# Row scatters without a bound: padding slots get rows of their own in a graph network kernel

**Trace summary.** One profiled execution on the slowest core, in us unless ns is written; L12 is line 12 of the kernel. 1 busy time (PEld: TensorE's weight loads), 2 busy tenths in 40 slices (PEclk: granted clock), 3 DMA queues, 4 the chain that ended last, 5 costly groups with the idle time before them and its releaser, 6 DMA issues. The chain is left out here.

```text
span 13222.5 us, 229631 instructions
## 1 busy us (share of the span) xinstructions
PE 9062.6 (69%) x51429; PEld 6811.3 (52%) x51626; DVE 7779.7 (59%) x18397; ACT 4272.6 (32%) x14053; POOL 8516.9 (64%) x9167
## 2 busy tenths in 40 slices
PE   8666666555555589799999998777777775444444
PEld 7555555444344478655555555545545474333333
DVE  9877777444334467566565554477777734333334
ACT  0322222111111156455555554455555432000002
POOL 0677777777777744566666663377777704777775
PEclk9877777655555599899999999999899966555555
DMA  5333333222222289566666665222222311222224
GB/s 198 47 50 49 49 49 49 59 75 74 74 74 73 69 277 321 165 186 185 184 185 184 184 184 128 51 56 56 56 56 56 54 24 54 52 52 52 52 52 58
DMA packets 2004069, 1307.26 MB, mean 99 GB/s; under 512 B 1477267, under 2 KB 1755599, under 8 KB 2003970
## 3 DMA queue, kind: packets, MB, share of 16 engines
q1 hardware_dynamic: 1679682, 604.85, 19.7%
q0 software_dynamic: 324288, 701.18, 19.0%
HBM read 939.12 MB, written 372.83 MB: 99 GB/s over the span
## 5 line engine op out<-in xcount | busy, mean ns | idle before, releaser
L1114 POOL DMA_INDIRECT edge_fs<-tab_a,edge_ix x1664 | 1615.8, 971 | 1076.7 <-ACT edge_ix L1235 564.0
L2090 POOL DMA_INDIRECT edge_ys<-tab,edge_ix x1664 | 1583.2, 951 | 905.6 <-issue 507.0
L461 POOL DMA_INDIRECT records<-place_pl,place_place x1568 | 1609.1, 1026 | 838.1 <-issue 477.2
L638 POOL DMA_INDIRECT by_src<-send_row,send_pl x1664 | 1683.8, 1012 | 516.2 <-issue 507.1
L1636 POOL DMA_INDIRECT edge_sv<-tab,edge_ix x1664 | 1613.2, 969 | 550.4 <-issue 420.8
L2134 PE MATMUL edge_psA<-edge_ys,edge_oh 128*128 128x128 f32 x3328 | 861.4, 440 | 1262.6 <-DMA edge_ys<-tab,edge_ix 1245.0
L2134 PEld LDWEIGHTS edge_psA<-edge_ys,edge_oh 128*128 128x128 f32 x3328 | 741.1, 328 | 1383.0 <-issue 1199.9
L1751 PE MATMUL edge_psA<-edge_oh,edge_m 128*128 128x128 f32 x6656 | 952.0, 302 | 566.1 <-DVE edge_m L1732 565.6
L1751 PEld LDWEIGHTS edge_psA<-edge_oh,edge_m 128*128 128x128 f32 x6656 | 868.7, 211 | 635.0 <-DVE agg L1691 613.1
L1262 PE MATMUL edge_psH<-edge_fd,edge_ohT 128*128 128x256 f32 x3328 | 923.6, 400 | 191.4 <-issue 108.5
L731 PE MATMUL send_psX<-x_res,send_ohT 128*128 x3328 | 802.5, 417 | 294.8 <-DVE send_ohT L675 176.2
(11 more groups left out here) (356 smaller groups left out, 22374.7 us busy)
## 6 DMA issues: line engine op xcount, KB each, us to landing
edge_fd<-tab_b SPq DMA_DIRECT2D x1664, 128.0 KB
max_row<-by_src SPq DMA_DIRECT2D x392, 256.0 KB, 4.2
running<-max_back POOLq DMA_DIRECT2D x392, 256.0 KB
records<-count_tmpl SPq DMA_DIRECT2D x64, 858.0 KB, 20.2
send_pl<-records SPq DMA_DIRECT2D x416, 132.0 KB, 2.4
edge_pl<-records SPq DMA_DIRECT2D x832, 50.0 KB
place_pl<-in_edge_attr SPq DMA_DIRECT2D x390, 100.0 KB
by_src<-send_row,send_pl POOLq DMA_INDIRECT x1664, 2.3
```

Source lines behind the costliest of these rows:

```text
L461: pool.indirect_dma_start(S.records[:], bass.IndirectOffsetOnAxis(ap=place[b][:, k:k + 1], axis=0), pl[b][:, k, :], None, bounds_check=bou ...
L638: pool.indirect_dma_start(S.by_src[:], bass.IndirectOffsetOnAxis(ap=at, axis=0), row[b][:, k, :], None, bounds_check=bound, oob_is_err=Fal ...
L1114: pool.indirect_dma_start(rows[b % len(rows)][:, k, :], None, table[:], bass.IndirectOffsetOnAxis(ap=ix[b][:, k:k + 1], axis=0)).then_inc( ...
L2090: pool.indirect_dma_start(ys[b][:, k, :], None, table, bass.IndirectOffsetOnAxis(ap=ix[b][:, k:k + 1], axis=0)).then_inc(s_got[b], 16)
```

**Old kernel.**

| what | value |
|---|---|
| median of 3 runs | 13217.96 us (13217.54 to 13225.31) |
| profiled execution, its own time | 13224.11 us |
| its span in the trace | 13222.5 us |
| busy: PE, VectorE, ScalarE, GpSimd | 9062.6, 7779.7, 4272.6, 8516.9 us |
| stage place, 354 to 2470 us: PE, VectorE, ScalarE, GpSimd busy | 1309.18, 1627.98, 625.23, 1611.01 us |
| stage send, 2470 to 4700 us: PE, VectorE, ScalarE, GpSimd busy | 1185.82, 892.21, 268.17, 1693.57 us |
| granted TensorE clock in place and in send (1.00 is full) | 0.78, 0.57 |
| share of time of the DMA engines in place and in send | 0.31, 0.28 |

**Task.**

```python
edge_index = jnp.stack([src, dst])        # edges come sorted by dst
x = _layernorm(x + L0(x, src, dst, ...))  # L0: segment_max(x[dst], src), then a linear layer
x = _layernorm(x + L1(x, edge_index, edge_attr_50, ...))
x = _layernorm(x + L2(x, ..., edge_attr_4, edge_attr_8, ..., src, dst, node_type_4))
x = _layernorm(x + L3(x, edge_index, edge_type_2, ...))
```

**Change tried.** Both scatters lose their bound. The records tensor gets 8 x 128 rows behind the 128 x 1664 records, and the base table gives padding edges positions there (128 rows for each of the 8 columns of a pair of groups). The tensor of sorted rows gets 128 x 1664 rows behind the sorted ones, and the template of an empty slot carries the number of a row there that belongs to this slot alone. For that the template is no longer one constant tile of 26 slots stored 64 times: two tiles of 32 slots take turns, and before each of the 52 stores GpSimd writes the row numbers into the tile with an iota, when the tile's earlier store has landed.

```diff
@@ count_phase
-        tmpl = ph.sb("tmpl", [P, 26, PC])
+        RW = 32
+        NC = NT // RW
+        tmpl = ph.sbs("tmpl", 2, [P, RW, PC])
...
-            sp.wait_ge(s_tmpl, 4)
+            sp.wait_ge(s_tmpl, 5)
             rec = S.records.rearrange("(p j) c -> p j c", p=P)
-            with sp.Fori(0, NT // 26) as i:
-                sp.dma_start(rec[:, bass.ds(i * 26, 26), :], tmpl[:]).then_inc(s_fill, 16)
+            for i in range(NC):
+                sp.wait_ge(s_own, i + 1)
+                sp.dma_start(rec[:, i * RW:(i + 1) * RW, :], tmpl[i % 2][:]).then_inc(s_filled[i % 2], 16)
...
-            sp.wait_ge(s_fill, 16 * (NT // 26 + 1))
+            sp.wait_ge(s_fill, 16)
+            for k in range(2):
+                sp.wait_ge(s_filled[k], 16 * len(range(k, NC, 2)))
             sp.wait_ge(s_x, 32)
...
@@ count_phase, gpsimd
+            pool.wait_ge(s_tmpl, 5)
+            for i in range(NC):
+                wait(pool, s_filled[i % 2], 16 * (i // 2))
+                pool.iota(tmpl[i % 2][:].bitcast(I32)[:, :, C_SPOS:C_SPOS + 1], pattern=[[1, RW], [1, 1]],
+                          base=P * TE + i * RW, channel_multiplier=NT,
+                          allow_small_or_imprecise_dtypes=True).then_inc(s_own, 1)
@@ count_phase, vector
-            v.memset(tmpl[:], 0.0).then_inc(s_tmpl, 1)
-            v.memset(zx[:], 0.0).then_inc(s_tmpl, 1)
-            v.wait_ge(s_tmpl, 2)
-            v.memset(tmpl[:, :, C_DL:C_DL0 + 1], -1.0).then_inc(s_tmpl, 1)
-            v.memset(tmpl[:].bitcast(I32)[:, :, C_SPOS:C_SPOS + 1], FAR).then_inc(s_tmpl, 1)
+            for t in (zx, *tmpl):
+                v.memset(t[:], 0.0).then_inc(s_tmpl, 1)
+            v.wait_ge(s_tmpl, 3)
+            for t in tmpl:
+                v.memset(t[:, :, C_DL:C_DL0 + 1], -1.0).then_inc(s_tmpl, 1)
...
-            v.memset(S.base[:, :, NBLK:], FARPOS).then_inc(s_base, 1)
+            v.memset(S.base[:, 0:G, NBLK:], FARPOS).then_inc(s_base, 1)
+            for k in range(2 * G):
+                v.memset(S.base[:, G + k, NBLK:], float(P * NT + P * k))
...
@@ place_phase, gpsimd
-            bound = pool.to_reg(P * NT - 1)
...
-                    pool.indirect_dma_start(S.records[:], bass.IndirectOffsetOnAxis(ap=place[b][:, k:k + 1], axis=0),
-                                            pl[b][:, k, :], None, bounds_check=bound, oob_is_err=False
-                                            ).then_inc(s_sent[b], 16)
+                    pool.indirect_dma_start(S.placed[:], bass.IndirectOffsetOnAxis(ap=place[b][:, k:k + 1], axis=0),
+                                            pl[b][:, k, :], None).then_inc(s_sent[b], 16)
...
@@ send_phase, gpsimd
-            bound = pool.to_reg(P * TE - 1)
...
-                    pool.indirect_dma_start(S.by_src[:], bass.IndirectOffsetOnAxis(ap=at, axis=0),
-                                            row[b][:, k, :], None, bounds_check=bound, oob_is_err=False
-                                            ).then_inc(s_sent[b], 16)
+                    pool.indirect_dma_start(S.sent[:], bass.IndirectOffsetOnAxis(ap=at, axis=0),
+                                            row[b][:, k, :], None).then_inc(s_sent[b], 16)
...
@@ program
-        S.records = dram("records", (P * NT, PC))
-        S.by_src = dram("by_src", (P * TE, D))
+        S.placed = dram("records", (P * NT + 8 * P, PC))
+        S.records = S.placed[0:P * NT, :]
+        S.sent = dram("by_src", (P * TE + P * NT, D))
+        S.by_src = S.sent[0:P * TE, :]
```

More of the change, by code:

```diff
@@ L172, in count_phase @@
         s_oh, s_free = ph.sems("s_oh"), ph.sems("s_free")
+        s_own, s_filled = ph.sem("s_own"), ph.sems("s_filled", 2)
         s_spread, s_tot = ph.sem("s_spread"), ph.sem("s_tot")
```

**Predicted.** GpSimd's chain of indirect DMAs was taken to bound place and send. The sum was 13218 - 136 (scatters without bound) + 8 (added work) = 13090 us, range 13035 to 13145.

**Effect.** The kernel needs nearly the same time, 0.39% less.

The changed kernel takes 13165.25 us (median of 7 runs, 13157.02 to 13173.03) against 13216.84 us before (7 runs, 13207.16 to 13225.31): ratio 0.9961, 95% interval 0.995 to 0.9973. That is 52 us faster, where 128 us were forecast. The way is right, the size is not; 13165 us lies outside the range.

A forecast was written before the change was run, and what follows sets the result against it.

The forecast's parts named there:

- What paces the stages: Place and send: GpSimd's indirect DMAs and issue gaps fill each stage, so a shorter scatter shortens it directly.
- The saving of a scatter: Place and send: removing the bound from 3232 scatters saves about 42 ns each, 136 us.
- Both ends: Scatter saving: 27 ns (87 us) if unbounded scatter equals unbounded gather; 53 ns (171 us) if bound costs as on a gather.
- the low end of the bracket: Place and send: an unbounded scatter equals an unbounded gather, saving 27 ns on each of 3232 scatters, 87 us.
- What the change adds: Count and send: new fill and padding writes stay hidden, base-table memsets cost 1 to 2 us; the sum adds 8 us.
- The strongest way to a loss: Count: two-buffer fill, paced by GpSimd round trips, outlasts count by some 150 us, giving 13250 us; slower overall had chance 0.04.
- Writing the padding rows: Send: 12,992 formerly dropped rows of 512 B, 6.6 MB, are written behind a stage whose transfers are not the limit.
- eight memsets of the base table: Near the end of count, on VectorE's path: they cost 1 to 2 us.

**Why the prediction had the way right and the size wrong.**

**The main cause of the result** is the price of the bound. GpSimd sets the pace of place and send, the two stages that scatter, and their 3232 scatters (row writes by indirect DMA, 128 rows each) got shorter when the bound went: 974 to 958 ns in the median, 22 ns in the mean, 72 us in all by the trace. With only the bound put back in the changed kernel (set so that it drops nothing) the scatters took 972 ns again, 68 us more in all, and the kernel 67 us more.

**What paces the stages: right.** The prediction said that GpSimd's chain of scatters and issue gaps fills place and send, so that a shorter scatter shortens the stage. Place's chain got 37.4 us shorter from first to last start with 37.3 us less busy time, send's 34.7 us with 34.6 us. GpSimd was busy 1002 and 991 ns in the mean with each unbounded scatter of place and send. The Trainium skill, "DMA: Bandwidth & Descriptors", section "SWDGE vs HWDGE vs iDMA", says that DMAs issued from GpSimd have their descriptors computed by software there; the trace's busy time fits that, but shows no more of what GpSimd does in it, and the section gives no price for a bound.

**The saving of a scatter: the step that failed.** The prediction took it between 27 ns (an unbounded scatter equals an unbounded gather) and 53 ns (the bound costs a scatter what it costs a gather), and set 42 ns, 136 us. Both ends were carried over from gathers (row reads by indirect DMA). The 53 ns are true for a gather: with a bound put on the gather of the last edge stage it went from 947 to 997 ns, and with the bound taken off the 98 gathers of the maxima these went from 1000 to 944 ns (the profiles of the changed kernel and of four other edits show 944 and 997 ns at these two places without the edits); with both edits the kernel took 81 us more. But for a scatter neither end holds: without a bound it takes 958 ns, 13 ns above an unbounded gather, and the bound adds 14 ns to its median (972 ns with it; the 974 ns of the profile before are 2 ns long, as its unchanged gathers are), less than a third of what it adds to a gather. Even the low end of the bracket, 87 us, lay above the 68 to 72 us that came. Why the two differ was not tried.

**What the change adds: right in count, not behind it.** The strongest way to a loss that the prediction named, a fill of the records through two buffers that outlasts count (the stage ahead of place) by some 150 us (13250 us; 150 us on its own sum would be 13240), did not come: the last store went out at 165.9 us, and place began at 364.2 us, 0.7 us earlier than before. Writing the padding rows left no mark either: with the bound put back and these rows written, send ran 2184.4 us from its first to its last scatter, against 2185.7 to 2189.9 us in four kernels that drop them. The prediction had 8 us for all it added, of which its working names only 1 to 2 us, for eight memsets of the base table; these took 59 ns each and started within 0.1 us, and no row stands behind the rest. The runs show about 17 us (0.05 to 0.24% of the kernel, with the bound put back). Between the profiles before and after 15.8 us are lost in the first edge stage, the first that gathers node rows for the edges, whose code is unchanged. There GpSimd does not set the pace; in the kernel after it waits for ScalarE to fill its index tile (waits of GpSimd in that stage; us in total, times, longest):

```profile
POOL edge_fs L1124 <- ACT edge_ix L1245: 619.6, 457, 47.4
POOL edge_fs L1124 <- issue: 482.1, 1207, 0.7
```

and before the same wait was shorter:

```profile
POOL edge_fs L1114 <- ACT edge_ix L1235: 564.0, 412, 47.4
POOL edge_fs L1114 <- issue: 512.7, 1252, 0.7
```

The gather itself takes 945 ns here, no more than before (947 ns), so the stage is not slower by GpSimd's own work. TensorE, the busiest engine there, was busy 2428.1 of 2651 us before and 2430.8 of 2666 us after, at a granted clock of 0.99 in both: the time was lost in its gaps and not by its clock. In the profiles of seven kernels (the one before, the changed one and five edits of them) the stage took 2643.5 to 2646.7 us wherever the two tensors had their old size and 2652.3 to 2666.2 us wherever they were enlarged, also with the old code and with the tensors declared in another order. But the old code with enlarged tensors was not measurably slower in time (ratio 0.9997 to 1.0015, and the same for the old code with the old sizes in another order), so this cause is hinted at, not shown: where the 17 us come from stays open.

**The sum.** Predicted: 136 us saved, 8 us added, 128 us faster. Found: 68 to 72 us saved in the trace, some 17 us given back, 52 us faster in measured time (36 to 66 us). Of the 76 us that are missing, 64 to 68 belong to the price of the bound on a scatter, the rest to what the change adds.

**What to carry to other kernels.**

In these runs a bound on an indirect DMA was paid on GpSimd for each instruction even when no index reached it, so where such instructions set the pace it can be worth giving the odd indices real rows; look for gathers first, since a bound cost 53 ns there and 14 ns on a scatter. When the trace has no row for the instruction that the change creates, a price carried over from another kind of instruction is a guess: let the range reach well below it. Part of a gain of half a per cent can be lost elsewhere, here some 17 of 68 us, so compare all stages by the first and last start of one line in each, in more than one profile.

**What the runs showed that was not expected.**

- The bound adds 53 ns to an indirect gather (944 to 997 ns) but only 14 ns to an indirect scatter (958 to 972 ns), 128 rows in each; on the scatter it did so for records of 264 bytes and rows of 512 bytes alike, and both gathers read rows of 512 bytes.
- In the mean the scatters gained more than in the median: 24 ns in place and 21 ns in send against 16 ns (25 and 18 against 14 ns by the run with the bound put back), so some of them gained more than the median. The median alone would have priced the change too low: 14 x 3232 is 45 us, and the scatters lost 68 us.
- Whether rows are dropped made no difference to a bounded scatter: 972 ns with padding dropped (the old code with larger tensors), 972 ns with all rows written.
